# Attention: pairs of head groups per instruction, two buffers of probabilities, values two steps behind the scores

**Profile.** The page is one execution under the profiler, slowest core; times in us unless marked ns, Lnnn a source line. Parts: engine busy times, 40 slices in busy tenths (PEclk is TensorE's granted clock), DMA queues, the critical chain, the costliest instruction groups (busy, mean ns, idle before and its releaser), DMA issues. The chain is left out here.

```text
span 592.3 us, 12637 instructions
## 1 busy us (share of the span) xinstructions
PE 493.4 (83%) x4393; PEld 362.4 (61%) x4398; DVE 426.4 (72%) x1004; ACT 357.2 (60%) x670; POOL 158.3 (27%) x198
## 2 busy tenths in 40 slices
PE   2678847389999999999999589999999752899677
PEld 1557734168888888888887447777777541333233
DVE  4897977746666575756656368888888468499977
ACT  0255984446454645545463247888888781999594
POOL 2000000080000000000000067777776246356400
PEclk9986666779999999999999959999999976799879
DMA  7760000000000000000000000000000000000015
GB/s 197 245 247 2 0 1 1 0 1 2 0 1 2 1 0 0 0 0 0 0 0 1 0 2 4 3 3 3 4 3 3 3 0 0 1 2 0 1 80 204
DMA packets 8370, 15.01 MB, mean 25 GB/s; under 512 B 3745, under 2 KB 4033, under 8 KB 8065
## 3 DMA queue, kind: packets, MB, share of 16 engines
q1 hardware_dynamic: 5136, 10.77, 5.0%
q10 hardware_dynamic: 3056, 3.56, 2.0%
q0 software_dynamic: 128, 0.03, 0.0%
HBM read 10.16 MB, written 4.19 MB: 24 GB/s over the span
## 5 line engine op out<-in xcount | busy, mean ns | idle before, releaser
L872 ACT ACTIVATE moe_high<-moe_act_h 128x512 fp32r<-128x512 f32 x64 | 40.5, 632 | 74.1 <-DVE moe_act_h L937 53.7
L1194 POOL TENSOR_TENSOR att_probs<-att_probs,att_inv 128x512 f32<-128x512 f32 x64 | 67.7, 1088 | 35.0 <-DVE att_inv L1157 35.0
L925 DVE TENSOR_TENSOR moe_low<-moe_act_h,moe_high 128x512 fp32r<-128x512 f32 x64 | 45.8, 716 | 33.2 <-ACT moe_high L872 32.0
L991 POOL COPY mask_pad<-gate_high 128x32 f32 (+1 forms) x16 | 2.9, 214 | 246.2 <-PE moe_bank L767 132.2
L937 DVE TENSOR_TENSOR moe_act_h<-moe_act_h,moe_bank 128x512 f32<-128x512 f32 x64 | 43.8, 684 | 24.2 <-ACT moe_act_h L883 19.1
L1493 PE MATMUL ffi_bank<-ffi_xq,gu_t 128*128 128x512 bf16 (+1 forms) x188 | 47.3, 398 | 6.7 <-DVE ffi_xq L1510 3.4
L802 PE MATMUL moe_bank<-moe_high,w_high 128*128 128x512 f32 x128 | 51.6, 403 | 0.5 <-DVE moe_low L925 0.5
L802 PE MATMUL moe_bank<-moe_low,w_high 128*128 128x512 f32 x128 | 51.2, 400 | 0.0
L883 ACT ACTIVATE moe_act_h<-moe_bank,b 128x512 f32<-128x512 f32 x64 | 43.6, 682 | 12.1 <-PE moe_bank L776 11.8
L802 PE MATMUL moe_bank<-moe_high,w_low 128*128 128x512 f32 x128 | 50.9, 398 | 0.0
L1226 ACT ACTIVATE att_probs_t<-att_bank 128x512 f32<-128x512 f32 x64 | 37.6, 610 | 21.4 <-PE att_bank L1085 21.3
(11 more groups left out here) (235 smaller groups left out, 1241.0 us busy)
## 6 DMA issues: line engine op xcount, KB each, us to landing
x_all<-in_x SPq DMA_DIRECT2D x8, 512.0 KB, 6.7
out<-ffo_y SPq DMA_DIRECT2D x8, 512.0 KB, 2.6
big<-in_w ACTq DMA_DIRECT2D x1, 1024.0 KB, 7.0
big<-in_w SPq DMA_DIRECT2D x1, 1024.0 KB, 9.6
big<-in_down ACTq DMA_DIRECT2D x1, 704.0 KB, 7.1
big<-in_gate ACTq DMA_DIRECT2D x1, 640.0 KB, 5.2
big<-in_up ACTq DMA_DIRECT2D x1, 640.0 KB, 6.3
big<-in_wq SPq DMA_DIRECT2D x1, 256.0 KB, 9.3
```

Of the source, the lines that this page charges most:

```text
L872: nc.scalar.activation(high[:, n % 2, :], act_h[:, n % 2, :], ACT.Copy).then_inc(high_ready, 1)
L925: nc.vector.tensor_tensor(low[:, n % 2, :], act_h[:, n % 2, :], high[:, n % 2, :].bitcast(F32), ALU.subtract).then_inc(low_ready, 1)
L1194: nc.gpsimd.tensor_tensor(part, part, bcast_last(inv[:, g, :], SEQ), ALU.mult).then_inc(norm_ready, 1)
```

**Starting point.**

| | us |
|---|---|
| time, median of 3 runs (594.03 to 597.22) | 594.36 |
| the profiled execution's own time | 594.1 |
| its span in the profile | 592.3 |
| first and last start of a scores matmul (L1063) | 341.0 and 456.3 |
| one attention step inside (402.57 to 410.10) | 7.53 |
| granted TensorE clock from 341 to 356 us / from 456 to 473 us | 0.56 / 1.00 |

**Task.**

```python
x = x + _L0_ffn_ref(_L0_cond_ref(...), ...)
x = x + _L1_ffn_ref(_L1_cond_ref(x, mask_SxS_bk1, cond_256, ...), ...)

def _L1_cond_ref(x, mask, conditioning, Wq, Wk, Wv, Wo, rms_scale, Wc, bc):
    B, S, E = x.shape                       # 64, 64, 256
    H = 16
    D = E // H
    scale = D ** (-0.5)
    def proj(W):
        return (x @ W.T).reshape(B, S, H, D).transpose(0, 2, 1, 3)
    q, k, v = (proj(Wq), proj(Wk), proj(Wv))
    scores = jnp.einsum('bhsd,bhtd->bhst', q, k) * scale
    scores = jnp.where(mask[None, None, :, :], -jnp.inf, scores)
    attn = jax.nn.softmax(scores, axis=-1)
    out = jnp.einsum('bhst,bhtd->bhsd', attn, v)
    out = out.transpose(0, 2, 1, 3).reshape(B, S, E)
    out = out @ Wo.T
    ...
```

**Patch.** Maxima, exponentials, sums, reciprocals and normalising each take two groups (128x1024) in one instruction, so the score banks are allocated as one tensor. The shift is still one matmul a group, two behind one wait. The probabilities get a second buffer. In TensorE's program the values move to two steps behind the scores, right behind them; then come shift 0 and 1, turn 0 and 1, shift 2 and 3, turn 2 and 3, and the projection. ScalarE takes the first pair's exponential ahead of the copies of turned groups 0 and 1.

```diff
--- before.py
+++ after.py
@@ -87,6 +87,9 @@
 
     def banks(self, n):
         return [self.scope.enter_context(self.nc.psum_tensor(f"{self.prefix}bank{i}", [P, CH], F32)) for i in range(n)]
+
+    def bank_set(self, name, n):
+        return self.scope.enter_context(self.nc.psum_tensor(self.prefix + name, [P, n, CH], F32))
 
     def sem(self, name):
         return self.scope.enter_context(self.nc.semaphore(self.prefix + name))
@@ -1006,13 +1009,15 @@
 
     with ExitStack() as scope:
         s = Memory(nc, scope, "att_")
-        bank = s.banks(8)
-        score_bank, turn_bank, val_bank, proj_bank = bank[0:4], bank[4:6], bank[6], bank[7]
+        score = s.bank_set("score", GROUPS)
+        score_bank = [score[:, g, :] for g in range(GROUPS)]
+        bank = s.banks(4)
+        turn_bank, val_bank, proj_bank = bank[0:2], bank[2], bank[3]
         par = s.sb("par", [P, 2])
         k_eo = s.sb("k_eo", [P, 2, 2, KT, 2, 2, SEQ])
         v_bd = s.sb("v_bd", [P, 2, 2, 2, HH, 2, DH])
         neg_max = s.sb("neg_max", [P, GROUPS, HH], BF16)
-        probs = s.sb("probs", [P, GROUPS, CH])
+        probs = s.sb("probs", [P, 2, GROUPS, CH])
         sums = s.sb("sums", [P, GROUPS, HH])
         inv = s.sb("inv", [P, GROUPS, HH])
         probs_t = s.sb("probs_t", [P, GROUPS, CH])
@@ -1038,6 +1043,13 @@
 
             return GROUPS * u + g + 1
 
+        def half(u, p):
+
+            return 2 * u + p + 1
+
+        def two(p):
+            return slice(2 * p, 2 * p + 2)
+
         def rows(g):
             return slice(32 * g, 32 * g + 32)
 
@@ -1055,34 +1067,36 @@
             def _(pe):
                 def scores(u):
                     pe.wait_ge(k_ready, u + 1)
-                    need(pe, exp_ready, unit(u - 1, GROUPS - 1))
+                    need(pe, exp_ready, half(u - 1, 1))
                     for x in range(2 * KT):
                         for g in range(GROUPS):
                             for b in range(2):
-                                half = slice(b * SEQ, (b + 1) * SEQ)
-                                nc.tensor.matmul(score_bank[g][half, block(x)], q_all[rows(g), 2 * u + x // KT, x % KT, half],
+                                seq = slice(b * SEQ, (b + 1) * SEQ)
+                                nc.tensor.matmul(score_bank[g][seq, block(x)], q_all[rows(g), 2 * u + x // KT, x % KT, seq],
                                                  k_eo[rows(g), u % 2, x // KT, x % KT, b, :, :].rearrange("p j n -> p (j n)"),
                                                  start=x == 0, stop=False, skip_group_check=True)
                     for g in range(0, GROUPS, 2):
                         for b in range(2):
                             for i in range(2):
-                                out, half = slice(b * SEQ, (b + 1) * SEQ), slice(i * SEQ, (i + 1) * SEQ)
-                                added = nc.tensor.matmul(score_bank[g + i][out, :], w["ident_b"][half, half],
-                                                         bcast_mid(w["mask_neg"][half, :], HH),
+                                out, seq = slice(b * SEQ, (b + 1) * SEQ), slice(i * SEQ, (i + 1) * SEQ)
+                                added = nc.tensor.matmul(score_bank[g + i][out, :], w["ident_b"][seq, seq],
+                                                         bcast_mid(w["mask_neg"][seq, :], HH),
                                                          start=False, stop=False, skip_group_check=True)
                                 if b == 1:
                                     added.then_inc(score_ready, 1)
 
-                def shift(u, g):
-                    pe.wait_ge(max_ready, unit(u, g))
-                    nc.tensor.matmul(score_bank[g][:, :], w["ident_b"][:, :], bcast_last(neg_max[:, g, :], SEQ),
-                                     start=False, stop=True, skip_group_check=True).then_inc(shift_ready, 1)
+                def shift(u, p):
+                    pe.wait_ge(max_ready, half(u, p))
+                    for g in (2 * p, 2 * p + 1):
+                        last = nc.tensor.matmul(score_bank[g], w["ident_b"][:, :], bcast_last(neg_max[:, g, :], SEQ),
+                                                start=False, stop=True, skip_group_check=True)
+                    last.then_inc(shift_ready, 1)
 
                 def turn(u, g):
-                    pe.wait_ge(norm_ready, unit(u, g))
+                    pe.wait_ge(norm_ready, half(u, g // 2))
                     need(pe, turned_copied, unit(u, g) - 2)
                     for x in range(2 * KT):
-                        last = nc.tensor.transpose(turn_bank[g % 2][:, block(x)], probs[:, g, block(x)], w["ident"][:, :])
+                        last = nc.tensor.transpose(turn_bank[g % 2][:, block(x)], probs[:, u % 2, g, block(x)], w["ident"][:, :])
                     last.then_inc(turned, 1)
 
                 def values(u):
@@ -1112,24 +1126,20 @@
                 def step(u):
                     if live(u):
                         scores(u)
+                    if live(u - 2):
+                        values(u - 2)
+                    if live(u):
+                        shift(u, 0)
                     if live(u - 1):
                         turn(u - 1, 0)
                         turn(u - 1, 1)
                     if live(u):
-                        shift(u, 0)
+                        shift(u, 1)
                     if live(u - 1):
                         turn(u - 1, 2)
-                    if live(u):
-                        shift(u, 1)
-                    if live(u - 1):
                         turn(u - 1, 3)
-                    if live(u):
-                        shift(u, 2)
-                        shift(u, 3)
                     if live(u - 2):
                         project(u - 2)
-                    if live(u - 1):
-                        values(u - 1)
 
                 every_quad(step)
 
@@ -1140,21 +1150,23 @@
                     nc.vector.tensor_copy(v_bd[0:SEQ, u % 2, :, :, :, 0, :].rearrange("p t b h d -> p (t b h) d"),
                                           v_all[0:SEQ, u, :, :]).then_inc(v_ready_v, 1)
 
-                def maximum(u, g):
-                    v.wait_ge(score_ready, unit(u, g | 1))
-                    need(v, shift_ready, unit(u - 1, g))
-                    nc.vector.tensor_reduce(neg_max[:, g, :], score_bank[g][:, :].rearrange("p (h n) -> p h n", n=SEQ),
+                def maximum(u, p):
+                    v.wait_ge(score_ready, unit(u, 2 * p + 1))
+                    need(v, shift_ready, half(u - 1, p))
+                    nc.vector.tensor_reduce(neg_max[:, two(p), :].rearrange("p g h -> p (g h)"),
+                                            score[:, two(p), :].rearrange("p g (h n) -> p (g h) n", n=SEQ),
                                             AX_X, ALU.max, negate=True).then_inc(max_ready, 1)
 
-                def sum_up(u, g):
-                    v.wait_ge(exp_ready, unit(u, g))
-                    nc.vector.tensor_reduce(sums[:, g, :], probs[:, g, :].rearrange("p (h n) -> p h n", n=SEQ),
+                def sum_up(u, p):
+                    v.wait_ge(exp_ready, half(u, p))
+                    nc.vector.tensor_reduce(sums[:, two(p), :].rearrange("p g h -> p (g h)"),
+                                            probs[:, u % 2, two(p), :].rearrange("p g (h n) -> p (g h) n", n=SEQ),
                                             AX_X, ALU.add).then_inc(sum_ready, 1)
 
-                def invert(u, g):
-                    v.wait_ge(sum_ready, unit(u, g))
-                    need(v, norm_ready, unit(u - 1, g))
-                    nc.vector.reciprocal(inv[:, g, :], sums[:, g, :]).then_inc(inv_ready, 1)
+                def invert(u, p):
+                    v.wait_ge(sum_ready, half(u, p))
+                    need(v, norm_ready, half(u - 1, p))
+                    nc.vector.reciprocal(inv[:, two(p), :], sums[:, two(p), :]).then_inc(inv_ready, 1)
 
                 def keep(u):
                     v.wait_ge(out_ready, u + 1)
@@ -1164,15 +1176,13 @@
                     if live(u - 3):
                         keep(u - 3)
                     if live(u):
-                        for g in range(GROUPS):
-                            maximum(u, g)
+                        maximum(u, 0)
+                        maximum(u, 1)
+                        values(u)
                         sum_up(u, 0)
-                        for g in range(1, GROUPS):
-                            sum_up(u, g)
-                            invert(u, g - 1)
-                        invert(u, GROUPS - 1)
-                    if live(u):
-                        values(u)
+                        invert(u, 0)
+                        sum_up(u, 1)
+                        invert(u, 1)
 
                 nc.vector.tensor_reduce(par[:, :], w["heads"][:, :].rearrange("p (i j) -> p j i", j=2), AX_X,
                                         ALU.add).then_inc(par_ready, 1)
@@ -1188,20 +1198,19 @@
```

(31 more changed lines are left out.)

**Estimate beforehand.** TensorE was taken to bound attention, busy 7.40 of 7.53 us a step. 594.4 us before, plus 9.9 for 16 longer steps and 1 for filling and draining, gave 605 us, range 597.5 to 609.

**Outcome.** New time over old: 1.0156, so slower.

| | before | changed |
|---|---|---|
| time, median (range), us | 595.2 (593.57 to 598.48) | 604.74 (602.24 to 607.75) |
| ratio | | 1.0156, 95% interval 1.0106 to 1.0205 |
| span of the profile, us | 592.3 | 600.4 |
| first scores matmul of attention, us | 341.0 | 340.9 |
| from there to the first instruction of the next stage | 132.8 | 140.1 |

The kernel became slower by 1.6%. Of the 8.1 us between the two spans, 7.3 lie in attention: 5.8 in the 13 steps from the third to the last start of the scores (98.1 us before, 103.9 after), 0.7 in the two steps ahead of them, and 0.8 in the drain behind the last scores.

The account below looks back on a forecast made before the run.

Parts of the forecast that it names:

- the 10.9 of the sum: Whole kernel: 9.9 us for 16 longer attention steps, plus about 1 us for filling and draining the pipeline.
- TensorE is the limit, and the change takes nothing from it: Attention step: TensorE busy 7.40 of 7.53 us; savings fall on other engines, gaining at best some 0.3 us a step.
- turn 2 waits for a copy that stands behind the exponentials: Attention step: turned group 0 is copied only after the pair's exponential, so turn 2 starts at 5.5 us, TensorE ready at 5.0.
- TensorE also waits for the maxima: Before shift 0 in attention: values end near 2.75 us, shift 0 starts at 3.1, so TensorE idles 0.3 us.
- The step was forecast at 8.15 us: Attention step: projection starts near 6.4 us and needs 1.82, to 8.2; the step grows from 7.53 to about 8.15.
- The growth was counted over 16 steps: Attention: the step's growth from 7.53 to about 8.15 us, taken by 16 steps, adds 9.9 us.
- 1 us on top: Filling and draining attention's pipeline: the longer instructions add about 1 us.
- The strongest way to a faster kernel: Attention: short exponentials and handovers, turn 2 never waits, 0.3 us a step saved, 590 us; faster by over 0.5%: chance 0.10.

**Why the prediction was right.**

The forecast was 605 us, slower; 604.74 was measured, slower by 1.56% (1.06% to 2.05%). That the number met so closely is partly luck: attention grew by 7.3 us and not by the 10.9 of the sum, and the profiled execution of the changed kernel was its fastest, 602.24 us, 2.5 below its median.

**TensorE is the limit, and the change takes nothing from it: right.** Before, it was busy 7.40 of 7.53 us a step. The pairs took 0.4 us of work from VectorE and 0.5 from GpSimd, and with the old orders of TensorE and ScalarE put back around the pairs the step was 7.50 us, the same as before. Work saved on engines that wait for another bought nothing here.

**The main cause is the order on ScalarE and TensorE: turn 2 waits for a copy that stands behind the exponentials. Right, and shown three ways.** A step grew by 0.45 us, of which 0.37 are idle time of TensorE (0.50 us against 0.13) and 0.08 busy time; 0.39 of the idle time stand before turn 2, the transposes of the third group. Only two PSUM banks take the transposes, so turn 2 needs the copy of turned group 0. In the changed program that copy stands behind a 1.02 us exponential, which itself waits for scores, maxima and shift; TensorE sat idle 0.39 us before turn 2, with a ready projection behind it. The new order with single-group instructions had the same wait, 0.41 us, and a step of 7.85. With the copies moved to just behind the first of four single exponentials, and all else as changed, the wait was gone and the usual step was 7.56 instead of 7.98. With the first turns and copies moved ahead of shift and exponential both of TensorE's waits were gone and the usual step was 7.21; pairs, second buffer and late values all stayed, so none of them makes the step long. These are readings of the step: in the whole time, other stages and uneven steps hid much of the gain (602.2 and 597.19 us).

**TensorE also waits for the maxima: right as an event, too large as a term.** The forecast had 0.3 us of idle time before shift 0. The trace has 0.27 us for the weight loads, but 0.12 for the matmuls (400.72 to 400.84). The wait stayed in the kernel with the copies between the exponentials (0.11, step 7.56) and in the one with pairs in the old order (0.12, step 7.50). In the new order without pairs it was absent, and the step was 0.13 us shorter than in the changed kernel: that is about what it adds there.

**The step was forecast at 8.15 us, and it is 7.98: the way up to turn 2 was mis-sized.** Turn 2 was put 5.5 us behind the scores and started at 5.20. Shift 0 started 2.91 us behind them, not 3.1, and the copy 0.92 us behind the start of the exponential (401.48 to 402.40), not 1.1. From turn 2 on the forecast was not too long: 0.9 us to the projection, where 0.96 were measured, and 1.82 for the projection in both. Its terms add up to 8.2 and not to 8.15.

**The growth was counted over 16 steps, and that is too many.** The 13 steps from the third start of the scores to the last grew by 5.8 us. The first two steps and the drain grew by 1.5 together, where the forecast had three steps' growth and 1 us on top, 2.9 in all. That makes 7.3 us against 10.9.

**The rest of the 9.5 us is not explained.** The medians differ by 9.5 us and the spans by 8.1, of which 1.0 lies behind attention in code that did not change. The interval of the ratio, 6.3 to 12.2 us, covers this gap.

**The strongest way to a faster kernel, turn 2 never waiting and only TensorE's idle 0.3 us a step removed, at 590 us: did not happen, but such a step exists.** The kernel that did turn 0 and 1 right behind the values, and their copies first, had a step of 7.21 us, 0.32 less than before. Its match with 0.3 is partly luck, for TensorE was idle only 0.13 us a step before (7.53 less 7.40); its busy time fell too, from 7.40 to 7.21. At least in part this is a matter of overlap: a row of matmuls that waits for nothing starts before the row ahead of it ends. The row behind the values started 1.04 us after their start in that kernel, but 1.22 after it in the changed kernel, where it waits. The whole time was 597.19 us against 595.53 (ratio 1.0008, 0.9972 to 1.0045): the gain was lost again in pauses of TensorE and ahead of attention.

**What to carry to other kernels.**

Where one engine works through a fixed program and is nearly full, look for each of its waits at what stands ahead of the releasing instruction on the other engine: an instruction that frees a buffer for the full engine belongs ahead of one that only feeds a later step. Fewer, longer instructions on engines that are not the limit were worth nothing by themselves here: a step of 7.50 us with them and 7.53 without. Compare orders by the step read from the trace as well as by the whole time, since four kernels lost 2.7 to 7.5 us ahead of attention, where nothing was changed. And count a wait by the starts of the rows around it: the one before shift 0 shows as 0.12 us of idle time, but the next row started 0.18 us later than where nothing waits (1.22 against 1.04).

**What the runs showed of the hardware beyond that.**

**One VectorE instruction took 4.88 us instead of 1.20.** It lies ahead of attention, in code that is the same in all kernels: a subtraction of two SBUF operands, while GpSimd does three subtractions of its own. First the timeline of the kernel before, then that of the kernel with turns and copies first:

```profile
124.32 1.20 DVE L925 TENSOR_TENSOR moe_low<-moe_act_h,moe_high 128x512 fp32r<-128x512 f32 x1 [0.70 <-ACT moe_high L872]
124.93 1.73 POOL L999 TENSOR_TENSOR wq<-big,wq 128x512 fp32r<-128x512 f32 x1
126.62 1.27 POOL L999 TENSOR_TENSOR wk<-big,wk 128x512 fp32r<-128x512 f32 x1
126.81 1.64 DVE L925 TENSOR_TENSOR moe_low<-moe_act_h,moe_high 128x512 fp32r<-128x512 f32 x1 [0.70 <-ACT moe_high L872]
```

```profile
124.09 4.88 DVE L928 TENSOR_TENSOR moe_low<-moe_act_h,moe_high 128x512 fp32r<-128x512 f32 x1 [0.70 <-ACT moe_high L875]
124.70 1.25 POOL L1002 TENSOR_TENSOR wq<-big,wq 128x512 fp32r<-128x512 f32 x1
125.92 1.25 POOL L1002 TENSOR_TENSOR wk<-big,wk 128x512 fp32r<-128x512 f32 x1
127.14 1.25 POOL L1002 TENSOR_TENSOR wv<-big,wv 128x512 fp32r<-128x512 f32 x1
```

In the first the engines take turns, and GpSimd's first subtraction is the longer one (1.73). In the second GpSimd runs three back to back at 1.25 and VectorE ends only behind the last. The kernel with the new order and no pairs shows the same (4.60 us). The 3.7 us more are most of the 4.4 us by which attention began later. The Trainium skill, "SBUF — State Buffer", section "Who interferes with whom", says that a VectorE instruction with two SBUF inputs contends with a GpSimd instruction that reads SBUF, for a pair of ports that works as an exclusive lock. The trace agrees that the two contend: 4.88 us beside three GpSimd subtractions, 0.69 where none runs (from 132.03 in the kernel before). That VectorE gets no turn between the three is what these two profiles add. What decides it stays open, with one profile of each kernel.

**The granted clock before attention differs too.** In the kernel with pairs in the old order, and in that with the copies between the exponentials, the 16 us ahead of attention (328 to 344) ran at a mean granted clock of 0.82; the kernel before and the changed one had 0.98 there (325 to 341). Two matmuls of 128x512 took 1.06 instead of 0.62 us as long as the lower of the two levels, 1.2 instead of 2.4 GHz, was granted. Both kernels began attention 2.7 us later than before. The kernel with the new order and no pairs had both, the long subtraction and a clock of 0.80 (332 to 348), and began attention 7.5 us later. The one with turns and copies first had 0.89 (329 to 345).

**TensorE can pause within a row of independent matmuls.** In the kernel with turns and copies first:

```profile
391.26 0.76 PE L1111 MATMUL att_bank<-att_probs_t,att_v_bd 128*32 128x64 f32 x39
...
392.77 0.58 PE L1111 MATMUL att_bank<-att_probs_t,att_v_bd 128*32 128x64 f32 x25 [0.76 <-issue]
```

The 64 matmuls of the values wait for nothing after the first, yet 0.76 us passed behind the 39th, with no releaser in the profile, and that step took 8.20 us. Its list of waits from 356 to 460 us has 1.8 us of such pauses in this row of matmuls, that of the kernel with the copies between the exponentials 1.4 (one of them also behind the 39th), and those of before and of the changed kernel list none there. What causes them was not settled.
